# Three of sixteen loads of x issued as DMAs of 64, 13 and 51 rows in place of one of 128

## The chip, the core and the metric

The kernel runs on one core of a Trainium2 chip. TensorE multiplies into PSUM, VectorE (DVE) and ScalarE (ACT) read PSUM and write SBUF, and SyncE (SP) issues every DMA. All DMAs share the core's 16 DMA engines. The metric is the time on the device in microseconds, the median of several runs.

## The reference

For 2048 batch rows, each with 32 fields of 64 numbers, every pair (i, j) of fields with i < j, 496 pairs in all, has its own 64 x 64 matrix W. The left field is multiplied by it, and the product is multiplied element by element with the right field:

```python
idx_i, idx_j = np.triu_indices(F, k=1)
vi = inputs[:, idx_i, :]
vj = inputs[:, idx_j, :]
vidots = jnp.einsum('bpd,pde->bpe', vi, W)
return vidots * vj
```

The input x is 2048 x 32 x 64 (16.8 MB), W is 496 x 64 x 64 (8.1 MB) and the output y is 2048 x 496 x 64 (260 MB), all in float32.

## The kernel before

The batch is cut into 16 tiles of 128 rows, one row to a partition of SBUF. All of W is loaded once and stays in `w_sb`. A tile of x has 2,048 numbers (8,192 bytes) in each row and lies in one of four buffers of `x_sb` (`X_BUFS`), tile t in buffer t mod 4.

The 496 pairs of a tile are worked in 31 fills of 16 pairs. One fill takes one of four slots of PSUM (`SLOTS`). TensorE turns x into `x_t` in two parts of 16 fields (`transposes`), ACT copies what was turned, and then TensorE multiplies the left fields with W into the slot (`multiply`). DVE multiplies the slot with the right fields, which it reads from `x_sb` directly, and writes into `ring`. The order of turns and fills is the list `ORDER`: the first part of tile t+1 is turned after fill 23 of tile t, the second part after fill 4 of the tile itself. PE waits for the load of a tile ahead of the turn of its first part.

`ring` has three places (`RING`), each for a chunk of 124 pairs, a quarter of a tile. A chunk is stored by one DMA of 128 rows with 7,936 numbers (31,744 bytes) each, so there are four stores to a tile and 64 in all. DVE may write a place again when the store of the chunk three earlier has landed (`wait_for_ring`, semaphores `stored`).

SP runs one queue in program order: the first parts of x and W, then the tiles 1 to 3 of x, then tile by tile the four stores. Before each store it waits until DVE has written the chunk (`freed`). After every second tile it issues two loads of x, those of the tiles three and four ahead: after tile 5 those of 8 and 9, after tile 7 those of 10 and 11, after tile 9 those of 12 and 13 (`load_x`, L149). A load counts up the semaphore `x_loaded` of its buffer.

Of the kernel before, what the change touches and what calls it, by code (L numbers as in the profile page):

```python
# [9 lines left out]
ROWS = 128  # L10
# [9 lines left out]
X_BUFS = 4  # L20
X_BATCH = 2
HEAD = 17
W_GROUPS = (0, 2, 5, 9, 13, 17, 21, 26, FILLS)

# [33 lines left out]
def runs(lo, hi, cuts):  # L60
    at, out = lo, []
    while at < hi:
        end = min(hi, first_pair(LEFT[at] + 1), (at // cuts + 1) * cuts)
        out.append((at, end))
        at = end
    return out
# [14 lines left out]
def parts_for(tile, fill):  # L81

    last_field = LEFT[(fill + 1) * FILL - 1]
    return [PLACE["turn", tile, part] for part in X_PARTS if part[0] <= last_field]


def entry(field, half):


    return field // 2 + (F // 2 if field % 2 != half else 0)  # L90


def bilinear_kernel(nc, x, w, y):
# [3 lines left out]
    with ExitStack() as ctx:  # L97
        place = (nc.sbuf_base + 63) // 64 * 64

        def sbuf(name, shape, dtype):  # L100
            nonlocal place
            size = 4
            for n in shape[1:]:
                size *= n
            place += size
            return nc.alloc_sbuf_tensor_at(name, shape, dtype, offset=place - size)
# [5 lines left out]
        x_sb = sbuf("x_sb", [ROWS, X_BUFS, F * D], fp32)  # L112
# [4 lines left out]
        def sem(name):  # L117
            return ctx.enter_context(nc.semaphore(name))

        x_loaded = [sem(f"x_loaded{b}") for b in range(X_BUFS)]  # L120
        x_head_loaded = sem("x_head_loaded")
        w_loaded = [sem(f"w_loaded{g}") for g in range(len(W_GROUPS) - 1)]
        ident_zero = sem("ident_zero")
# [7 lines left out]
        def in_ring(place, pairs):  # L131
            return ring[:, place * D:(place + pairs) * D]

        def in_psum(slot, lo, hi):
            at = lo % FILL * D
            return psum[:, slot, at:at + (hi - lo) * D]
# [5 lines left out]
        @block.sync  # L142
        def _(sp):
            def load_w(g):
                lo, hi = W_GROUPS[g] * PIECE, W_GROUPS[g + 1] * PIECE
                sp.dma_start(w_sb[:, lo:hi], w[:, lo:hi]).then_inc(w_loaded[g], 16)

            def load_x(tile):
                sp.dma_start(x_sb[:, tile % X_BUFS, :], x[tile, :, :]).then_inc(x_loaded[tile % X_BUFS], 16)  # L149

            def store(tile, c):
                last = ((c + 1) * CHUNK - 1) // FILL
                by_vector = PLACE["products", tile, last]
                sp.wait_ge(freed[by_vector % SLOTS], by_vector // SLOTS + 1)
                r = (tile * STORES + c) % RING
                sp.dma_start(y[tile, c, :, :], in_ring(r * CHUNK, CHUNK)).then_inc(stored[r], 16)

            sp.dma_start(x_sb[:, 0, 0:HEAD * D], x[0, :, 0:HEAD * D]).then_inc(x_head_loaded, 16)
            load_w(0)
            sp.dma_start(x_sb[:, 0, HEAD * D:], x[0, :, HEAD * D:]).then_inc(x_loaded[0], 16)  # L160
            for g in range(1, len(w_loaded)):
                load_w(g)
            for tile in range(1, X_BUFS):
                load_x(tile)
            for tile in range(TILES):
                for c in range(STORES):
                    store(tile, c)

                if (tile + 1) % X_BATCH == 0:
                    for later in range(tile + 1 - X_BATCH + X_BUFS, min(tile + 1 + X_BUFS, TILES)):  # L170
                        load_x(later)
            for r in range(RING):
                sp.wait_ge(stored[r], 16 * len(range(r, TILES * STORES, RING)))

        @block.tensor
        def _(pe):
            def transposes(slot, buf, part):

                for at, field in enumerate(range(part[0], part[1], 2)):
                    turn = nc.tensor.transpose(psum[:, slot, at * ROWS:(at + 1) * ROWS],  # L180
                                               x_sb[:, buf, field * D:(field + 2) * D], ident[:, :])

                turn.then_inc(filled[slot], 2)

            def multiply(slot, fill):
                halves = [runs(fill * FILL + h * BANK_PAIRS, fill * FILL + (h + 1) * BANK_PAIRS, BANK_PAIRS)
                          for h in range(2)]
                for together in zip_longest(*halves):
                    for h, run in enumerate(together):
                        if run is None:  # L190
                            continue
                        lo, hi = run
                        rows = slice(h * D, (h + 1) * D)
                        col = (fill * BANK_PAIRS + lo % BANK_PAIRS) * D
                        product = nc.tensor.matmul(in_psum(slot, lo, hi), x_t[rows, entry(LEFT[lo], h), :],  # L195
                                                   w_sb[rows, col:col + (hi - lo) * D], start=True, stop=True)
                        if hi % BANK_PAIRS == 0:
                            product.then_inc(filled[slot], 1)

            seen = [0] * SLOTS  # L200

            def wait_for_freed(slot, times):
                if times > seen[slot]:
                    seen[slot] = times
                    pe.wait_ge(freed[slot], times)

            pe.wait_ge(ident_ready, 1)
            for n, (kind, tile, which) in enumerate(ORDER):
                slot = n % SLOTS
                wait_for_freed(slot, n // SLOTS)  # L210
                if kind == "products":
                    if tile == 0 and which in W_GROUPS:
                        pe.wait_ge(w_loaded[W_GROUPS.index(which)], 16)
                    for part in parts_for(tile, which):
                        wait_for_freed(part % SLOTS, part // SLOTS + 1)
                    multiply(slot, which)
                else:
                    if tile == 0 and which[0] == 0:
                        pe.wait_ge(x_head_loaded, 16)
                    elif tile == 0 or which[0] == 0:  # L220
                        pe.wait_ge(x_loaded[tile % X_BUFS], 16 * (tile // X_BUFS + 1))
                    transposes(slot, tile % X_BUFS, which)

        def wait_for_fill(engine, n):
# [65 lines left out]
```

## Time and profile before

| | |
|---|---|
| Median of 3 runs | 683.03 us (682.97 to 683.04) |
| The profiled execution | 683.09 us |
| Its span, first to last instruction | 681.3 us |
| PE busy | 582.5 us, 85% |
| DVE busy | 598.3 us, 88% |
| ACT busy | 98.0 us, 14% |
| DMA queue of the kernel | 98.4% of 16 engines' span |
| Moved | 285.43 MB, mean 419 GB/s |

Busy times are those of the profiled execution and share its span. The busy time of PE is that of pipelined matmuls whose ends are modelled. The share of the DMA queue is a mean over the 16 engines and the whole span, so it doesn't tell whether all of them have work until the end. A landing is the moment at which the last engine has finished its part of a DMA. Of a store that is issued at 266.21 us and lands 22.76 us later, the time includes what was queued ahead of it.

### The profile page before, as it was taken

The page shows a single profiled execution, that of the slowest core. Times are in us where ns is not written, and L with a number is a line of the kernel's source. Part 1 is how long each engine was busy: PE and PEld are TensorE (multiplying, and loading weights), DVE is VectorE, ACT ScalarE, POOL GpSimd, SP SyncE. Part 2 cuts the span into 40 slices and gives each one's busy share as a digit, 9 for nine tenths or more (in the row PEclk, how much of TensorE's full clock was granted, in tenths as well). Part 3 has the DMA queues.
Part 4 walks back from the last instruction along what each step waited for, and adds up shares of the span by engine and source line. Part 5 has one row for each costly group of instructions (what it writes and reads, how often), then busy time and mean ns, then how long its engine had stood idle before and what let it go on. Part 6 is the DMA issues. An engine that isn't in the chain of part 4 may idle for free.

```text
span 681.3 us, 7571 instructions
## 1 busy us (share of the span) xinstructions
PE 582.5 (85%) x3136; PEld 325.7 (48%) x3136; DVE 598.3 (88%) x992; ACT 98.0 (14%) x97; POOL 0.7 (0%) x6
## 2 busy tenths in 40 slices
PE   4979999799887999799996999969998699899960
PEld 3555554545446454364543645445454545445430
DVE  2989999699988999799997999979999799999990
ACT  2111110111110111110111102011110111103000
POOL 0000000000000000000000000000000000000000
PEclk9989999799997999989998999989999899999995
DMA  8999999999999999999999999999999999999995
GB/s 342 435 431 433 428 434 432 423 440 428 429 425 434 429 439 413 427 432 426 436 392 434 434 426 427 395 422 440 422 428 390 439 425 420 422 420 424 415 425 242
DMA packets 12850, 285.43 MB, mean 419 GB/s; under 512 B 1424, under 2 KB 1424, under 8 KB 1936
## 3 DMA queue, kind: packets, MB, share of 16 engines
q1 hardware_dynamic: 12816, 284.96, 98.4%
q8 instruction: 24, 0.39, 0.2%
q14 instruction: 10, 0.08, 0.0%
HBM read 24.90 MB, written 260.05 MB: 418 GB/s over the span
## 4 chain that ended last, share of the span: by engine, by line
DMA 64%; DVE 27%; PE 5%; issue 1%; ACT 0%; DVEq 0%
DMA y<-ring 63%; DVE ring L261 27%; PE psum L195 5%; DMA x_sb<-x 1%; PE psum L180 0%; ACT x_t L245 0%; ACT x_t L243 0%; ACT x_t L244 0%; DVEq L232 0%; DVEq L97 0%
## 5 line engine op out<-in xcount | busy, mean ns | idle before, releaser
L261 DVE TENSOR_TENSOR ring<-psum,x_sb 128x256 f32<-128x256 f32 (+14 forms) x992 | 598.3, 685 | 64.5 <-DMA y<-ring 47.5
L195 PE MATMUL psum<-w_sb,x_t 64*128 64x512 f32 (+7 forms) x2880 | 546.8, 499 | 68.9 <-DVE ring L261 53.5
L195 PEld LDWEIGHTS psum<-w_sb,x_t 64*128 64x128 f32 x2880 | 297.6, 192 | 300.5 <-DVE ring L261 237.7
L243 ACT COPY x_t<-psum 128x1024 f32<-128x1024 f32 x32 | 32.4, 1012 | 531.0 <-PE psum L180 531.0
L180 PEld LDWEIGHTS psum<-ident,x_sb 128*128 128x128 f32 x256 | 28.1, 143 | 32.5 <-DVE ring L261 26.8
L180 PE MATMUL psum<-ident,x_sb 128*128 128x128 f32 x256 | 35.8, 284 | 7.4 <-DMA x_sb<-x 5.4
L244 ACT COPY x_t<-psum 64x1024 f32<-64x1024 f32 x32 | 32.3, 1008 | 0.4
L245 ACT COPY x_t<-psum 64x1024 f32<-64x1024 f32 x32 | 32.1, 1003 | 0.4
L243 ACT ACT_TABLE_LOAD x1 | 1.3, 1283 | 0.7 <-PEq L283 0.7
L269 POOL TENSOR_SCALAR_AFFINE_SELECT ident<-ident 128x128 f32<-128x128 f32 x1 | 0.3, 292 | 0.2 <-POOL ident L267 0.2
L267 POOL MEMSET ident<- 128x128 f32 x1 | 0.2, 204 | 0.3 <-POOLq L283 0.3
L283 POOL MEMSET const-bfloat16-1.0<- 128x1 bf16 x1 | 0.1, 101 | 0.0
L283 POOL MEMSET const-uint8-127<- 128x1 uint8 x1 | 0.1, 101 | 0.0
L283 POOL MEMSET const-float32-0.0<- 128x1 f32 x1 | 0.1, 98 | 0.2 <-issue 0.2
L283 POOL MEMSET const-float32-1.0<- 128x1 f32 x1 | 0.1, 98 | 0.0
## 6 DMA issues: line engine op xcount, KB each, us to landing
y<-ring SPq DMA_DIRECT2D x64, 3968.0 KB, 18.0
x_sb<-x SPq DMA_DIRECT2D x15, 1024.0 KB, 22.1
w_sb<-w SPq DMA_DIRECT2D x4, 1024.0 KB, 12.4
w_sb<-w SPq DMA_DIRECT2D x2, 1280.0 KB, 18.9
w_sb<-w SPq DMA_DIRECT2D x1, 768.0 KB, 7.7
x_sb<-x SPq DMA_DIRECT2D x1, 544.0 KB, 4.5
w_sb<-w SPq DMA_DIRECT2D x1, 512.0 KB, 5.6
x_sb<-x SPq DMA_DIRECT2D x1, 480.0 KB, 6.3
```

Of the source, the lines that this page charges most:

```text
L180: turn = nc.tensor.transpose(psum[:, slot, at * ROWS:(at + 1) * ROWS], x_sb[:, buf, field * D:(field + 2) * D], ident[:, :])
L195: product = nc.tensor.matmul(in_psum(slot, lo, hi), x_t[rows, entry(LEFT[lo], h), :], w_sb[rows, col:col + (hi - lo) * D], start=True, sto ...
L243: nc.scalar.copy(x_t[:, same, :], turned)
L244: nc.scalar.copy(x_t[0:D, other, :], turned[D:ROWS])
L245: nc.scalar.copy(x_t[D:ROWS, other, :], turned[0:D]).then_inc(freed[n % SLOTS], 1)
L261: last = nc.vector.tensor_tensor(in_ring(at + lo - first, hi - lo), in_psum(n % SLOTS, lo, hi), right_factors(tile, lo, hi), ALU.mult)
L267: nc.gpsimd.memset(ident[:, :], 0.0).then_inc(ident_zero, 1)
L269: nc.gpsimd.affine_select(out=ident[:, :], in_=ident[:, :], compare_op=ALU.not_equal, fill=1.0, base=0, pattern=[[-1, ROWS]], channel_mult ...
L283: nc = bacc.Bacc("TRN2", target_bir_lowering=False, num_devices=1)
```

## The change

The loads of tiles 8, 10 and 12 are issued as three DMAs of consecutive rows, 0 to 63, 64 to 76 and 77 to 127, on the same queue and with the same semaphore. The number that PE waits for counts the DMAs of all loads into the buffer so far. All other loads, all stores and all instructions of the other engines stay.

```diff
+X_PARTED = (8, 10, 12)
+X_CUTS = (0, 64, 77, ROWS)
...
+def x_rows(tile):
+
+    cuts = X_CUTS if tile in X_PARTED else (0, ROWS)
+    return list(zip(cuts, cuts[1:]))
...
             def load_x(tile):
-                sp.dma_start(x_sb[:, tile % X_BUFS, :], x[tile, :, :]).then_inc(x_loaded[tile % X_BUFS], 16)
+                for lo, hi in x_rows(tile):
+                    sp.dma_start(x_sb[lo:hi, tile % X_BUFS, :], x[tile, lo:hi, :]).then_inc(
+                        x_loaded[tile % X_BUFS], 16)
...
-                        pe.wait_ge(x_loaded[tile % X_BUFS], 16 * (tile // X_BUFS + 1))
+                        dmas = sum(len(x_rows(t)) for t in range(tile % X_BUFS, tile + 1, X_BUFS))
+                        pe.wait_ge(x_loaded[tile % X_BUFS], 16 * dmas)
```

In SP's queue before the change, from the stores of tiles 4 and 5 to those of tiles 8 and 9, the pairs of loads stand between groups of eight stores (partitions x numbers in each row):

```order
L156 DMA y<-ring 128x7936 x8
L149 DMA x_sb<-x 128x2048 x2
L156 DMA y<-ring 128x7936 x8
L149 DMA x_sb<-x 128x2048 x2
L156 DMA y<-ring 128x7936 x8
```

The same stretch of the queue with the change:

```order
L168 DMA y<-ring 128x7936 x8
L160 DMA x_sb<-x 64x2048
L160 DMA x_sb<-x 13x2048
L160 DMA x_sb<-x 51x2048
L160 DMA x_sb<-x 128x2048
L168 DMA y<-ring 128x7936 x8
L160 DMA x_sb<-x 64x2048
L160 DMA x_sb<-x 13x2048
L160 DMA x_sb<-x 51x2048
L160 DMA x_sb<-x 128x2048
L168 DMA y<-ring 128x7936 x8
```

Three smaller DMAs stand where the first load of a pair stood. The second load of the pair and the stores keep their places.

## Rows read from the trace of the kernel before

**Rows 1.** The page's slices: DMA busy tenths and GB/s in 40 slices.
```profile
DMA  8999999999999999999999999999999999999995
GB/s 342 435 431 433 428 434 432 423 440 428 429 425 434 429 439 413 427 432 426 436 392 434 434 426 427 395 422 440 422 428 390 439 425 420 422 420 424 415 425 242
```
**Rows 2.** The page's packets and its queue: packets, MB, share.
```profile
DMA packets 12850, 285.43 MB, mean 419 GB/s; under 512 B 1424, under 2 KB 1424, under 8 KB 1936
...
q1 hardware_dynamic: 12816, 284.96, 98.4%
...
HBM read 24.90 MB, written 260.05 MB: 418 GB/s over the span
```
**Rows 3.** The page's DMA issues: number, KB each, median us to landing.
```profile
y<-ring SPq DMA_DIRECT2D x64, 3968.0 KB, 18.0
x_sb<-x SPq DMA_DIRECT2D x15, 1024.0 KB, 22.1
```
**Rows 4.** The page's chain that ended last, by line.
```profile
DMA y<-ring 63%; DVE ring L261 27%; PE psum L195 5%; DMA x_sb<-x 1%; PE psum L180 0%; ACT x_t L245 0%; ACT x_t L243 0%; ACT x_t L244 0%; DVEq L232 0%; DVEq L97 0%
```
**Rows 5.** Waits: us in total, times, longest us.
```profile
DVE ring L261 <- DMA y<-ring: 47.5, 29, 5.0
...
PE psum L180 <- DMA x_sb<-x: 5.4, 1, 5.4
```
**Rows 6.** Waits of SyncE's queue.
```profile
SPq L156 <- DVE ring L261: 620.0, 64, 15.5
```
**Rows 7.** The chain from 45 to 101 us: start us, us, what.
```profile
45.69 17.25 DMA y<-ring
...
63.03 9.31 DVE ring L261 x13
...
72.41 9.29 DVE ring L261 x16
...
83.28 17.11 DMA y<-ring
```
**Rows 8.** The chain from 576 to 643 us.
```profile
576.42 18.05 DMA y<-ring
...
623.97 18.84 DMA y<-ring
```
**Rows 9.** Two long stretches: us, engines busy, PEclk, DMA share, GB/s.
```profile
50.00:100.00 50.00, 48.30 (x276) 26.65 (x275) 49.73 (x86) 9.07 (x9) 0.00 (x0) 1.00 1.00 432
...
335.00:650.00 315.00, 280.31 (x1502) 153.05 (x1500) 289.25 (x478) 45.35 (x45) 0.00 (x0) 0.98 1.00 422
```
**Rows 10.** The last microseconds, in the same columns.
```profile
670.00:673.00 3.00, 0.00 (x0) 0.00 (x0) 0.00 (x0) 0.00 (x0) 0.00 (x0) 0.50 1.15 497
673.00:674.00 1.00, 0.00 (x0) 0.00 (x0) 0.00 (x0) 0.00 (x0) 0.00 (x0) 0.50 0.15 64
674.00:675.00 1.00, 0.00 (x0) 0.00 (x0) 0.00 (x0) 0.00 (x0) 0.00 (x0) 0.50 0.07 32
...
679.00:680.00 1.00, 0.00 (x0) 0.00 (x0) 0.00 (x0) 0.00 (x0) 0.00 (x0) 0.50 0.07 32
```
**Rows 11.** The chain around the loads of tiles 8 and 9.
```profile
246.79 18.01 DMA y<-ring
...
266.21 22.76 DMA y<-ring
...
290.47 4.01 PE psum L195 x11
...
299.80 18.18 DMA y<-ring
```
**Rows 12.** Line L149's issues (ns min/median/max), and their time to landing.
```profile
L149 SPq DMA_DIRECT2D x_sb<-x x15: 433/917/1275, 6.4 to 503.8; - x15
...
DMA to landing us min/median/max: 19.9/22.1/27.5
```
**Rows 13.** SyncE's timeline around 256 and 338 us: start us, us, what.
```profile
255.99 2.39 SPq L149 DMA_DIRECT2D x_sb<-x  x2
...
338.24 1.81 SPq L149 DMA_DIRECT2D x_sb<-x  x2
```

## The prediction

> **What bounds the kernel now.** I read the slices of the page first: the 16 DMA engines are 0.9 or more busy in every slice but the first and the last, at 413 to 440 GB/s in most [rows 1]. The reader should see that almost nothing is idle there. Then the queues: 284.96 MB pass through one queue, and 260.05 MB of all are written to HBM [rows 2], which is y; the loads of x are 15 DMAs of 1 MB and two smaller ones beside 64 stores of 3,968 KB [rows 3]. The chain that ended last lies 63% in y<-ring [rows 4]. The waits say the same from the other end: DVE waited 47.5 us in all for a store to leave its ring place, while PE waited for a load of x once, 5.4 us at the start [rows 5], and SyncE stood 620.0 us waiting for DVE [rows 6]. So the transfers set the time, with DVE close behind them.
>
> A store is complete only when the last of the 16 engines is through with its share, so the next question is whether the 16 keep pace. They don't. Early, one landed store of the chain (45.69 + 17.25 = 62.94 us) and the one four stores later (83.28 + 17.11 = 100.39 us) are 37.45 us apart, 9.36 us a store [rows 7]; the two rows of 9.3 us between them are one ring chunk of DVE work each, and the two stores already queued make it four. Late, 594.47 us and 642.81 us have three chunks of DVE work between them and so lie five stores apart: 9.67 us each [rows 8]. A store is 128 rows of 31,744 bytes, so 9.36 us is 434 GB/s over 16 engines. Yet from 335 to 650 us the engines moved 422 GB/s on average, where from 50 to 100 us they moved 432 [rows 9]. The end shows who is late: from 674 us on the DMA share is 0.07 at 32 GB/s, where 1/16 is 0.0625 and 32 GB/s is one packet of 31,744 bytes in the microsecond: a single engine works, and goes on so for about 7 us after the other 15 [rows 10]. The end of the kernel is that engine's last packet. I call it the late engine.
>
> How far the others can get ahead has a bound. After a store lands, 10.8 us pass (266.21 + 22.76 = 288.97 to 299.80 us) until the store that takes its place is issued [rows 11]; two stores, 19.3 us of the late engine's time, are queued when it lands. An engine 7 to 8 us ahead therefore runs dry. By the cadences the others gain 0.31 us a store. With a gap that opens near 100 us they are some 5 us ahead at 256 us (16 stores) and at the bound near 330 us. From there they idle instead: (434 - 422) / 434 x 315 us = 8.7 us for a mean engine; without the late one's own slower pace (3% of 315 us over 16 = 0.6), spread over 15, it is 8.6 us each, in 31 stores 0.28 us a store.
>
> **The change, part by part.** Three loads are cut in three. Bytes, tiles, DVE's waits and all stores stay.
>
> *Issue.* Six more issues on SyncE, each 0.43 to 1.28 us, 0.92 in the median [rows 12]: 1.8 us more per cut load, 2.6 at most. The two loads at 255.99 us took 2.4 us of SyncE, and the next store is issued at 266.21 us, when DVE is through with it [rows 11, 13]. So 7.8 us of waiting hide it: cost 0; without that cover 5.5 us in all.
>
> *Arrival.* A load of x lands in 19.9 to 27.5 us [rows 12] and is issued two tiles ahead; two tiles are 82.2 us, from one pair of loads to the next [rows 13]. PE's wait for the new count ends when the last part has landed. Behind it stand PE's transposes, ACT's copies, and the products of the next tile. Even 10 us more in landing costs 0; beyond the cover every microsecond would count in full.
>
> *Where the rows go.* This is the term that matters. The 89 DMAs before (64 + 17 + 8) explain all 12,816 packets of the queue [rows 2]: 89 x 128 whole rows, and 89 x 16 small ones, the 1,424 under 512 B. So a row goes as one packet, each DMA signals from 16 engines, and 128 rows are 8 an engine. How 64, 13 or 51 rows are dealt no row shows. With whole rows there are two ends. As evenly as can be: 4, then 0 or 1, then 3 or 4 rows, 7 to 9 in place of 8. In equal shares, to as many of the 16 engines as divide the count: 16 x 4, 13 x 1, 3 x 17. If each DMA begins at the same first engine, three engines then get 22 rows, ten get 5 and three get 4. I take equal shares, since every DMA of this trace has them; the other end stays as a rival.
>
> The Trainium skill agrees with the choice: in "DMA: Bandwidth & Descriptors", the section on why a DMA increments its semaphore by 16, the engine count is the largest up to 16 that divides the slowest dimension of both sides, and on SyncE's queue they are the lowest-numbered. The same page's latency section calls engines 7 and 15 usually the slower ones; no row here tells the late engine's number.
>
> *Price of a row.* A store with two loads queued ahead of it took 22.76 us to land, one without 18.01 [rows 11]: 4.75 us for 16 rows an engine, 0.297 us a row. Per cut load the three engines are 14 rows or 4.2 us later; the late engine, if it is one of the other 13, is 3 rows (0.89 us) or 4 rows (1.19 us) earlier.
>
> *The sum.* I follow both against the late engine's old schedule. Take a lead of 6.0 us for the three at 256 us, between the 5 of the cadences and the 7 of the end. First cut load: 6.0 - 4.2 = 1.8. Eight stores at 0.28 us regain 2.2 (they no longer idle): 4.0. Second: -0.2; regained: 2.0. Third, at about 420 us: -2.2, so now they are the last. The 24 stores of tiles 10 to 15 give back 6.7: they end 4.5 us ahead of the old end. The late engine ends 3 x 0.89 = 2.7 or 3 x 1.19 = 3.6 us ahead of it, less than 4.5, so it sets the end again. Does it run dry while stores wait for the three? After the third load it is 3.6 + 2.2 = 5.8 us ahead of them, under the 7 at which an engine is dry: no. The profiled execution took 683.09 us, for a span of 681.3; the median of the runs is 683.03. 683.09 - 2.7 = 680.4, 683.09 - 3.6 = 679.5. Ten engines would give the first and three the second; I take 680.0 between them, since no row says which.
>
> **The rivals.**
>
> *The late engine is one of the three.* For it: 3 in 16 by count, and no row excludes it. Then there is no lead to use up: 3 x 4.2 = 12.5 us, 695.6 us. This is the case on the other side, and it decides as soon as the 14 extra rows fall on that engine.
>
> *The three don't regain.* If lateness came from what an engine has queued and not from the engine, they would keep what they lose: 6.0 - 12.5 = -6.5, 689.6 us. Against it: 8.6 us of idle time each is in the 422 GB/s. The turning point: they must regain 12.5 - 6.0 + 2.7 = 9.2 us in 40 stores, 0.23 each; the idle row gives 0.28 (11.2 us), the cadences 0.31. The margin is 2.0 us, so one of the three that begins with less than the mean lead could end last, at 680 to 684.
>
> *Rows are dealt evenly.* Then nothing shows: one row more or less on the late engine in each is 3 x 0.3 = 0.9 us either way; 683.0.
>
> *The transfer is hidden anyway.* A load has 82 us to arrive, so its shape couldn't matter. Against it: the stores behind it on the same engines are on the chain and land 4.75 us later for two loads [rows 11]. It gives 683.0 too, and is counted with the case before.
>
> **How the numbers follow.** Equal shares with the late engine outside the three and again last: 0.60, at 679.0 to 681.5. The three regain too little: 0.11, from 680.5 to 689.6, with 0.02 of it still faster and 0.02 no change. The late engine among the three: 0.14. Nothing that shows: 0.13. Another cause: 0.02, half no change and half slower. The range 678.6 to 686.5 holds the first and fourth case and most of the second, 0.82. A measurement here tells about 0.2% (1.4 us) from no change: faster by more 0.62, within it 0.16, slower by more 0.22.
>
> **What the profile after would show.** The small packets count the engines: 95 DMAs with 16 signals each are 1,520, while three cut loads on 16, 13 and 3 engines are 1,424 + 3 x (32 - 16) = 1,472. From about 256 us the GB/s should dip behind each cut load and stand higher than before between them; stores behind the third cut load should land later than 22.76 us after issue, by some 2 to 4 us. At the end a single engine should again work alone, for a shorter time than 7 us. PE should wait for x only at the start. Wrong would be 1,520 small packets (dealt evenly); store landings later by 4 us with the first cut load at once, and a longer tail of one engine (the late one is among the three); or two or three engines in the tail (they don't regain).

## The result: slower by 0.25%

The changed kernel takes 684.88 us in the median of 10 runs (684.49 to 685.35), the kernel before on the same chip 683.12 us (682.95 to 683.55): a ratio of 1.0025 with a 95% interval of 1.0015 to 1.0035. The forecast was 680.0 us, faster by 0.45%. The profiled execution took 685.14 us, 2.05 us more than the one of before, and its span is 683.4 us against 681.3.

The page's slices and queue after the change, in the columns of [rows 1] and [rows 2]:

```profile
DMA  8999999999999999999999999999999999999997
GB/s 346 430 437 436 425 435 428 429 431 428 431 419 434 426 438 377 405 434 423 437 377 430 395 430 424 394 407 393 417 440 393 427 437 430 430 430 430 439 426 308
DMA packets 12898, 285.43 MB, mean 418 GB/s; under 512 B 1472, under 2 KB 1472, under 8 KB 1984
...
q1 hardware_dynamic: 12864, 284.96, 98.6%
```

There are 48 packets more than before, all of them small, and the small ones are 1,472: exactly 1,424 + 3 x (16 + 13 + 3 - 16). So 64, 13 and 51 rows run on 16, 13 and 3 engines, as forecast. The GB/s fall to 377 in the slices behind the first two cut loads (slices 16 and 21), and from about 547 us on, up to the last slice, they stand at 426 to 439 where they were 415 to 425 before.

The chain after the change, start and duration in us. Each of the rows with 22 to 27 us is the first store behind a pair of loads, each with 17 us a store without loads ahead of it:

```profile
266.50 25.04 DMA y<-ring
```
```profile
349.31 27.13 DMA y<-ring
```
```profile
415.51 17.08 DMA y<-ring
...
434.00 27.39 DMA y<-ring
...
462.80 17.30 DMA y<-ring
...
500.45 17.11 DMA y<-ring
...
518.97 22.58 DMA y<-ring
```

And the same places before, where [rows 11] has the first:

```profile
348.56 22.73 DMA y<-ring
```
```profile
411.42 18.00 DMA y<-ring
...
430.83 22.71 DMA y<-ring
...
493.63 18.02 DMA y<-ring
...
513.06 22.76 DMA y<-ring
```

The reader should add start and duration and compare the same store in both. Behind the first pair it lands at 291.54 us after the change and at 288.97 before: 2.57 us late. Behind the second, 376.44 against 371.29: 5.15. Just ahead of the third pair, 432.59 against 429.42: 3.17. Behind it, 461.39 against 453.54: 7.85. Ahead of the fourth pair, which is not cut, 517.56 against 511.65: 5.91; behind it, 541.55 against 535.82: 5.73. At the end 2.05 are left. The third cut load makes the landings 4.68 us later, and the second does the same: the last signal of the store ahead of it comes 0.48 us late (357.22 against 356.74), the store behind it 5.15. The first makes them only about 2.2 us later (the store ahead of it is 0.33 us late). Between the cuts a part is given back.

A landing tells only of the last engine. The trace also keeps the signal with which each of the 16 engines ends its share of a store, and so tells what the other engines did; where the text below gives the time of one engine, it is that signal.

The longest wait of DVE for a store is 9.8 us, where it was 5.0 [rows 5]:

```profile
DVE ring L274 <- DMA y<-ring: 50.0, 21, 9.8
...
PE psum L192 <- DMA x_sb<-x: 5.4, 1, 5.4
```

The wait of 9.8 us stands behind the third cut load. DVE's timeline there, with the idle time in brackets, and then the transfers in that place, in the columns of [rows 9]:

```profile
439.74 11.98 DVE L274 TENSOR_TENSOR ring<-psum,x_sb 128x768 f32<-128x768 f32 x19
461.48 4.94 DVE L274 TENSOR_TENSOR ring<-psum,x_sb 128x512 f32<-128x512 f32 x9 [9.76 <-DMA y<-ring]
```
```profile
455.00:460.00 5.00, 0.00 (x0) 0.00 (x0) 0.00 (x0) 0.00 (x0) 0.00 (x0) 0.60 0.98 425
460.00:463.00 3.00, 0.17 (x2) 0.17 (x4) 1.52 (x3) 0.00 (x0) 0.00 (x0) 0.50 0.30 127
```

For those 3 us the engines are 30% busy: three of 16 would be 0.19. The others have no work left, since the next store was issued only at 462.80 us, 1.4 us after the landing at 461.39. The packets show thirteen engines idle. The late engine is one of them: it ends its share of the last queued store at 462.12 us and twelve engines, it among them, begin the next between 463.64 and 463.78. The same place before, where DVE waited too, kept them at 0.91:

```profile
450.00:453.00 3.00, 0.00 (x0) 0.00 (x0) 0.00 (x0) 0.63 (x1) 0.00 (x0) 1.00 0.91 392
```

The end, to be held against [rows 10]:

```profile
677.00:678.00 1.00, 0.00 (x0) 0.00 (x0) 0.00 (x0) 0.00 (x0) 0.00 (x0) 0.50 0.88 381
678.00:679.00 1.00, 0.00 (x0) 0.00 (x0) 0.00 (x0) 0.00 (x0) 0.00 (x0) 0.50 0.23 95
679.00:680.00 1.00, 0.00 (x0) 0.00 (x0) 0.00 (x0) 0.00 (x0) 0.00 (x0) 0.50 0.22 95
680.00:681.00 1.00, 0.00 (x0) 0.00 (x0) 0.00 (x0) 0.00 (x0) 0.00 (x0) 0.50 0.22 95
681.00:682.00 1.00, 0.00 (x0) 0.00 (x0) 0.00 (x0) 0.00 (x0) 0.00 (x0) 0.50 0.08 32
```

95 GB/s are three packets of 31,744 bytes that begin in the microsecond and 32 GB/s one. A packet takes 1.18 us, so three a microsecond come from three or four engines. The signals tell which. A signal is a packet of 4 bytes, and in stretches as short as 0.05 us it shows as a share of 0.01 with 0 GB/s. The last two before, and then the last four after the change:

```profile
675.00:675.05 0.05, 0.00 (x0) 0.00 (x0) 0.00 (x0) 0.00 (x0) 0.00 (x0) 0.50 0.01 0
680.40:680.45 0.05, 0.00 (x0) 0.00 (x0) 0.00 (x0) 0.00 (x0) 0.00 (x0) 0.50 0.01 0
```
```profile
681.10:681.15 0.05, 0.00 (x0) 0.00 (x0) 0.00 (x0) 0.00 (x0) 0.00 (x0) 0.50 0.01 0
681.45:681.50 0.05, 0.00 (x0) 0.00 (x0) 0.00 (x0) 0.00 (x0) 0.00 (x0) 0.50 0.01 0
681.90:681.95 0.05, 0.00 (x0) 0.00 (x0) 0.00 (x0) 0.00 (x0) 0.00 (x0) 0.50 0.01 0
682.45:682.50 0.05, 0.00 (x0) 0.00 (x0) 0.00 (x0) 0.00 (x0) 0.00 (x0) 0.50 0.01 0
```

Before, the late engine ended 5.5 us after the next one and 6.5 to 6.9 us after the other fourteen. Now four engines work to the end. The last is the late engine, known by its packets, which take about 1.21 us up to 664 us where those of the others take 1.18. It ends 0.7, 1.1 and 1.5 us after the three that got 22 rows, and 4.0 us or more after the rest.

### The profile page after: what moved, and what is told of

Read it like the earlier page. It is cut to its first block, busy times and chain, and to the rows that moved or that the text cites. A ratio compares the mean times of both kernels' runs of the same rounds, so it can differ in the third digit from the quotient of the medians.

```text
span 683.4 us, 7577 instructions
## 1 busy us (share of the span) xinstructions
PE 583.5 (85%) x3136; PEld 329.1 (48%) x3136; DVE 596.8 (87%) x992; ACT 98.1 (14%) x97; POOL 0.7 (0%) x6
## 2 busy tenths in 40 slices
DMA packets 12898, 285.43 MB, mean 418 GB/s; under 512 B 1472, under 2 KB 1472, under 8 KB 1984
## 4 chain that ended last, share of the span: by engine, by line
DMA 56%; DVE 35%; PE 5%; issue 1%; ACT 0%; DVEq 0%
DMA y<-ring 55%; DVE ring L274 35%; PE psum L207 4%; DMA x_sb<-x 1%; PE psum L192 0%; ACT x_t L258 0%; ACT x_t L256 0%; ACT x_t L257 0%; DVEq L245 0%; DVEq L107 0%
## 5 line engine op out<-in xcount | busy, mean ns | idle before, releaser
L207 PEld LDWEIGHTS psum<-w_sb,x_t 64*128 64x128 f32 x2880 | 301.0, 194 | 299.4 <-DVE ring L274 235.5
```

## The experiments

Twelve kernels ran besides the change. All but one change only the list of the cut tiles and the places of the cuts. The ratio is to the kernel before on the same chip.

| | tiles | rows of the parts | us | ratio, 95% interval |
|---|---|---|---|---|
| the change | 8, 10, 12 | 64, 13, 51 | 684.88 | 1.0025 [1.0015, 1.0035] |
| two parts | 8, 10, 12 | 120, 8 | 685.53 | 1.0036 [1.0024, 1.0049] |
| even parts | 8, 10, 12 | 64, 16, 48 | 684.83 | 1.0024 [1.0016, 1.0033] |
| tile 8 only | 8 | 64, 13, 51 | 683.70 | 1.0007 [0.9998, 1.0016] |
| thirteens | 8, 10, 12 | 64, 13, 13, 13, 13, 12 | 687.54 | 1.0063 [1.0049, 1.0076] |
| seven engines | 8, 12 | 119, 9 | 690.14 | 1.0097 [1.0083, 1.0111] |
| columns | 8, 10, 12 | 128, 128, 128 | 683.82 | 1.0006 [0.9998, 1.0015] |
| halves | 8, 10, 12 | 64, 64 | 686.09 | 1.0049 [1.0035, 1.0063] |
| two cuts | 8, 10 | 64, 13, 51 | 683.81 | 1.0007 [0.9998, 1.0016] |
| four engines | 8, 12 | 68, 60 | 684.04 | 1.0015 [1.0003, 1.0027] |
| six engines | 8, 12 | 102, 26 | 692.07 | 1.0134 [1.0120, 1.0148] |
| later third | 8, 10, 14 | 64, 13, 51 | 684.79 | 1.0024 [1.0014, 1.0035] |
| middle | 8, 10, 12 | 32, 64, 32 | 684.66 | 1.0022 [1.0012, 1.0031] |

### First round: which engine is late, and do DMAs cost by their number?

My theory was the one of the prediction, with the three engines last for longer than I had worked out. The rivals were a cost for each DMA, and a late engine in another place.

**Two parts.**

```diff
-X_CUTS = (0, 64, 77, ROWS)
+X_CUTS = (0, 120, ROWS)
```

> Loads of tiles 8, 10 and 12 as 120 and 8 rows: in equal shares 15 engines with 8 rows each, then the first eight engines with one row more. The sixteenth engine gets none. If the late engine is the sixteenth, it is spared 24 rows x 0.297 us = 7.1 us, the others had more lead than that together with their idle time, so about 676 us. If the late engine is another, it gets 0 or 3 rows more: 683.1 to 684.0 us. If the number of DMAs alone costs (six instead of three), 0.9 us over before, 684.0 us.

It took 685.53 us, 2.3 more than before. The late engine is not the sixteenth: another engine's signal comes 8.8 us ahead of the last one behind the first cut, and that is the one without rows. And 9 rows instead of 8 explain only 0.9 us of the loss.

**Even parts.**

```diff
-X_CUTS = (0, 64, 77, ROWS)
+X_CUTS = (0, 64, 80, ROWS)
```

> The same three loads as 64, 16 and 48 rows: as many DMAs as in the change, but 4 + 1 + 3 = 8 rows on every engine. If the loss of the change comes from the dealing of rows, the time is that of before, 683.1 us. If it comes from nine DMAs in place of three (issue, signals), the time is that of the change, 684.9 us.

It took 684.83 us. With the same 8 rows on every engine the whole of the change's loss was there. So the theory that only the dealing of rows costs was refuted, and something about the parts themselves costs 1.6 us.

**Tile 8 only.**

```diff
-X_PARTED = (8, 10, 12)
+X_PARTED = (8,)
```

> Only the load of tile 8 is cut into 64, 13 and 51 rows. My theory is that three engines become last, and that the late engine runs dry only when cuts follow each other too fast: after one cut the three have 40 stores to regain, the late engine keeps what it was spared, 3 or 4 rows, 0.9 to 1.2 us: 681.9 to 682.2 us. Rival: each cut costs the same, a third of the 1.76 us of the change: 683.7 us.

It took 683.70 us. This is the rival's number, though its interval holds no change too, and my 681.9 to 682.2 was wrong: the late engine didn't come out ahead even after a single cut.

**Thirteens.**

```diff
-X_CUTS = (0, 64, 77, ROWS)
+X_CUTS = (0, 64, 77, 90, 103, 116, ROWS)
```

> The three loads as 64, 13, 13, 13, 13 and 12 rows: engines one to twelve get 9 rows, the thirteenth 8, the last three 4. No engine is overloaded by 14 rows. If the late engine is one of the last three, it is spared 12 rows, 3.6 us: 679.5 us. If it is one of engines four to thirteen, it gets 3 rows more and the time is 683.1 to 684.0 us.

It took 687.54 us, 4.3 more than before. The late engine is not among the last three, and even 3 rows more would explain only 0.9 us. A load in six parts of 64 to 12 rows costs more than one in three.

### Second round: number of DMAs, or the partitions that they reach?

A DMA of 64 rows writes 64 of the 128 partitions, with all 16 engines. My new theory: engines that write into few partitions at once wait for each other. The Trainium skill, "SBUF — State Buffer", section on the DMA port swizzle, says that partitions 0 to 63 lie on eight of sixteen ports and 64 to 127 on the other eight, "the trap". The next runs agree: with halves the engines spent 7.50 us on a pair of loads that took them 5.60 before, though no view shows a port.

**Columns.**

```diff
-X_CUTS = (0, 64, 77, ROWS)
+X_CUTS = (0, 11 * D, 22 * D, F * D)
...
-                    sp.dma_start(x_sb[lo:hi, tile % X_BUFS, :], x[tile, lo:hi, :]).then_inc(
+                    sp.dma_start(x_sb[:, tile % X_BUFS, lo:hi], x[tile, :, lo:hi]).then_inc(
```

> Loads of tiles 8, 10 and 12 cut into three DMAs by columns, 704, 704 and 640 numbers of all 128 rows: as many DMAs as with 64, 16 and 48 rows, and 8 rows an engine in each. If what 64, 16 and 48 rows lost (1.6 us) is that a DMA of few partitions reaches only some of the ways into SBUF, so that engines that load at the same time wait for each other, the columns cost nothing or little: 683.1 to 683.6 us. If each added DMA costs the engines 0.27 us, it is 684.8 us again.

It took 683.82 us, 0.4 over before, and its interval holds no change; it has as many DMAs as the even parts.

**Halves.**

```diff
-X_CUTS = (0, 64, 77, ROWS)
+X_CUTS = (0, 64, ROWS)
```

> The same loads as 64 and 64 rows: two DMAs, each in one half of the partitions. By a cost per added DMA: 3 x 0.27 = 0.8 us over before, 683.9 us. By partitions reached, all rows of the load go through one half at a time, so it loses as much as 64, 16 and 48 rows or more: 684.8 to 686 us.

It took 686.09 us: fewer DMAs than the even parts, and 2.7 us lost, just above the range that I had given.

**Middle.** This one ran last, and asks whether small blocks or few rows in a DMA would do the same.

```diff
-X_CUTS = (0, 64, 77, ROWS)
+X_CUTS = (0, 32, 96, ROWS)
```

> The loads of tiles 8, 10 and 12 as 32, 64 and 32 rows: 2 + 4 + 2 = 8 rows on every engine, nine DMAs, and the 64 rows in the middle are rows 32 to 95, half of them in each half of the partitions, where 64 and 64 rows had each DMA in one half. If what 64 and 64 rows lost (2.7 us) comes from the partitions that a DMA reaches, only the outer 32 + 32 rows still pay: about half, 684.4 to 684.9 us. If it comes from fewer rows in a DMA, from reading x in smaller blocks or from the number of DMAs, it is as much or more: 686 us and up.

It took 684.66 us, 1.4 over before: half of the loss of the halves, with half of the rows in DMAs that stay in one half of the partitions. The chain shows it at the first cut load, where before the store behind the pair took 22.76 us [rows 11]. For columns, middle, even parts and halves, in this order:

```profile
266.23 22.85 DMA y<-ring
```
```profile
266.98 23.15 DMA y<-ring
```
```profile
266.22 23.60 DMA y<-ring
```
```profile
266.53 23.75 DMA y<-ring
```

All four put 8 rows of 8 KB in all on every engine, and the landing comes 0.1, 0.4, 0.8 and 1.0 us later. The packets of the loads show it more directly. This is the time in us that the mean engine spent on the packets of a pair's two loads, for the same bytes each time:

| | first pair | second | third | fourth, uncut |
|---|---|---|---|---|
| before | 5.60 | 5.71 | 5.81 | 5.95 |
| columns | 5.61 | 5.66 | 5.85 | 5.87 |
| middle | 6.87 | 7.07 | 6.78 | 5.68 |
| even parts | 7.53 | 7.31 | 7.20 | 5.50 |
| halves | 7.50 | 7.20 | 6.90 | 5.68 |

So a DMA that reaches all 128 partitions costs the engines the same in one piece or in three, and one that reaches fewer costs them more. Neither the number of DMAs nor smaller pieces of a row make it slower by themselves (columns), nor do fewer rows in a DMA: the middle has fewer in two of its three than the halves and lost less. Halves and even parts cost the engines about the same here, yet the halves took 1.1 us longer (in the profiled executions 0.4); these runs don't tell why.

**Two cuts.**

```diff
-X_PARTED = (8, 10, 12)
+X_PARTED = (8, 10)
```

> The change without tile 12: only the loads of tiles 8 and 10 are 64, 13 and 51 rows. My theory from the landings of the change: at the second cut the late engine is about where it was before, and only behind the third is it over 7 us ahead of the three and runs dry. Then two cuts cost next to nothing: 683.0 to 683.5 us, and the third costs the rest. Rival: every cut costs alike, 0.6 us: 684.3 us.

It took 683.81 us, 0.4 over before where the rival wanted 1.2. So the cuts do not cost alike. Each against before on its own chip, one cut cost 0.47 us, two 0.42 and three 1.76: nothing is added by the second, and 1.3 by the third. The time is 0.3 us above my range. DVE's timeline behind the second cut load, and the transfers there, show that engines began to run dry here already, which I had put at the third:

```profile
377.41 2.88 DVE L274 TENSOR_TENSOR ring<-psum,x_sb 128x512 f32<-128x512 f32 x5 [9.70 <-DMA y<-ring]
```
```profile
376.00:379.00 3.00, 0.25 (x2) 0.25 (x4) 1.59 (x3) 0.00 (x0) 0.00 (x0) 0.50 0.28 119
```

But by the signals the late engine was not among the dry ones: it kept its schedule within 0.2 us from here to the third pair. Only at that pair, which this kernel doesn't cut, did it lose 1.2 us: its rows of the second load took some 3.4 us in place of 2.5.

### Which engine is the late one

**Seven engines.**

```diff
-X_PARTED = (8, 10, 12)
-X_CUTS = (0, 64, 77, ROWS)
+X_PARTED = (8, 12)
+X_CUTS = (0, 119, ROWS)
```

> Loads of tiles 8 and 12 as 119 and 9 rows. In equal shares 119 rows are 17 rows on each of the first seven engines, and 9 rows one on each of nine. By the runs so far the late engine is one of the first eight (120 and 8 rows did not relieve it) and not one of the first three. If it is the eighth, it gets 1 row instead of 8, 4 us less over two cuts, and the cuts are 165 us apart, so the seven regain their 10 extra rows between: about 679.5 us. If it is the fourth to seventh, it gets 20 rows more in all: 689 us or more.

It took 690.14 us, 6.8 over before: 20 rows more on the late engine, 0.34 us each.

**Four engines**, with `X_CUTS = (0, 68, ROWS)`, and **six engines**, with `X_CUTS = (0, 102, ROWS)`, both for tiles 8 and 12.

> Loads of tiles 8 and 12 as 68 and 60 rows. In equal shares 68 rows are 17 on each of the first four engines and 60 are 4 on each of fifteen, so four engines have 21 rows and the next eleven 4. By the runs so far the late engine is the fourth, fifth, sixth or seventh. If it is the fourth: 13 rows more in each cut, 7.7 us and more, about 691 us. If it is the fifth to seventh: 4 rows less in each, and half of the partitions at a time against it: 682 to 684 us.

> Loads of tiles 8 and 12 as 102 and 26 rows: 17 rows on each of the first six engines, then 2 on each of thirteen, so six have 19 rows and seven 2. If the late engine is the seventh: 6 rows less in each cut, 680 to 682 us. If it is the fourth to sixth: 11 rows more in each, 6.5 us, about 690 us.

They took 684.04 and 692.07 us. With four engines loaded the loss is 0.8 us, with six it is 8.8 us for 22 rows more, 0.40 each. So the late engine is the fifth or the sixth of the 16, if every DMA begins at the same one. The signals of the store behind the first cut bear it out. With four engines loaded, four are last and the late engine is the fifth, 1.8 us ahead of the last; it keeps losing about 0.3 us a store to them until it is last itself. With six loaded, six stand 4.6 us and more behind the other ten, and the last of the six keeps the pace of 9.7 us a store: the late engine is one of them. The counts of small packets bear the equal shares out in these shapes as well: 102 and 26 rows on 6 and 13 engines, twice, are 1,424 + 2 x 3.

```profile
DMA packets 12856, 285.43 MB, mean 414 GB/s; under 512 B 1430, under 2 KB 1430, under 8 KB 1942
```

The Trainium skill's "DMA: Bandwidth & Descriptors" has engines 7 and 15 as usually the slower ones, in its section on latency and other measured facts. The Trainium skill ties its guess at a reason to DMAs that are issued from GpSimd, and here SyncE issues all of them. In these runs, numbered from 0, it is 4 or 5.

### Later third

```diff
-X_PARTED = (8, 10, 12)
+X_PARTED = (8, 10, 14)
```

> The change with its third cut moved from tile 12 to tile 14, so that 165 us lie between the second and the third in place of 82. My theory: the three regain 4.5 us in 16 stores in place of 2.2, so the late engine is some 6 us ahead of them at the most, not 8, and doesn't run dry: 683.2 to 684.0 us. Rival: each cut costs 0.6 us wherever it stands, 684.9 us as the change.

It took 684.79 us, 1.5 over before and nearly as much as the change, so the expectation was wrong. Its last microseconds say what I had left out:

```profile
678.00:679.00 1.00, 0.00 (x0) 0.00 (x0) 0.00 (x0) 0.00 (x0) 0.00 (x0) 0.50 0.22 95
679.00:680.00 1.00, 0.00 (x0) 0.00 (x0) 0.00 (x0) 0.00 (x0) 0.00 (x0) 0.50 0.22 95
680.00:681.00 1.00, 0.00 (x0) 0.00 (x0) 0.00 (x0) 0.00 (x0) 0.00 (x0) 0.50 0.15 63
```

By their signals four engines work to the end, and the late engine is the first of them to finish, 1.4 us ahead of the last. With only 16 stores left behind the last cut, at about 0.28 us each, the three haven't regained what they lost and set the end themselves. The late engine did not run dry, as expected, and ended 0.3 us earlier than in the kernel before. DVE waited 9.78 us behind the third cut here too, so wider spacing didn't prevent that wait:

```profile
541.51 5.00 DVE L274 TENSOR_TENSOR ring<-psum,x_sb 128x256 f32<-128x256 f32 x10 [9.78 <-DMA y<-ring]
```

No kernel was faster than before, and none of the runs points to one that would be. With equal shares on the lowest-numbered engines, the fifth or sixth is spared only by a part that runs on at most four, and the one kernel that has just that, 17 rows on each of four engines, lost 0.8 us.

## Why the prediction was wrong

**The dealing of rows was right.** 64, 13 and 51 rows run on 16, 13 and 3 engines (1,472 small packets), and the late engine is none of the three: it is the fourth from last behind the first cut, and its signals show 4 + 1 rows of the third cut load. Issue on SyncE cost nothing that shows: the columns kernel has six DMAs more and loses 0.4 us, which is not clear of no change. PE waited for x only at the start, 5.4 us as before.

**The step that failed first is the lead.** "Take a lead of 6.0 us for the three at 256 us." The store behind the first cut load lands 2.57 us late. With the price of 4.7 us that the next cuts show, the last of the three had a lead of about 2.1 us, or 2.4 if the 0.33 us by which the store ahead was late already are taken off. In the kernel before, the engine nearest to the late one was 2.3 us ahead of it at that store, while the mean of the 15 was 5.3 us at the store just ahead of the loads. I had taken the lead of the mean engine, from GB/s and from the end of the kernel, where all 15 had had 300 us to idle up to it; and even there the nearest was 5.5 us ahead and not 7. The landing of a store goes by the last of the three, not by their mean. I had named this as a margin of 2 us in the rival "the three don't regain"; the lead alone was 3.6 to 3.9 too large.

**The price of a row was too small.** 4.2 us for 14 rows was forecast; from 432.59 us to the store behind the third cut load the lag went from 3.17 to 7.85, 4.7 us, 0.33 us a row. And a term was missing: the same 8 rows an engine cost 0.4 to 1.0 us more in landing when a DMA reaches only a part of the partitions. I had said that the bytes stay and had looked only at where rows go among the engines, not at where they land in SBUF.

**The step that cost most is what the late engine gains.** I had it 3 x 0.89 = 2.7 to 3 x 1.19 = 3.6 us ahead of its old schedule. With 3 rows less in each cut load, it came 0.6 us ahead in all three together. Against the kernel before its signals are 0.33 us late ahead of the first cut and 0.47 behind it, 0.48 and 0.09 around the second, 0.02 and -0.34 around the third. The missing term is why: in the third cut load its 4 rows of the first part took 1.5 us, where 8 rows took 2.5 before.

**"Does it run dry: no" was wrong.** I worked out 5.8 us between the late engine and the three after the third cut, under the bound of 7. With the lead 3.9 us smaller and three prices 0.5 us higher it is above the bound: behind the third cut the late engine's signal comes 8.2 us ahead of the landing. The row at 460 to 463 us shows the transfers at 0.30. DVE waited 9.76 us for the landing at 461.39, and the next store is issued 1.4 us after it. The late engine stood idle from 462.12 to 463.64 us, 1.5 us, and went from 0.63 us ahead of its old schedule to 0.82 behind it. After the second cut twelve engines ran dry, but not the late one.

**And it lost again where nothing was cut.** At the fourth pair of loads, tiles 14 and 15, the late engine goes from 0.86 to 2.57 us behind its old schedule. About 1.1 of it is the second load, whose 8 rows took it some 3.5 us where they took 2.5 before; the prediction put nothing on an uncut pair. The other 0.6 is one slow store of 10.2 us. The kernel before has such a store as well, later, so that this part comes back, and 2.05 are left.

**The regaining was right.** From 5.15 us late behind the second cut the stores were 3.17 late six stores later, 0.33 each; from 7.85 they came to 5.73 in eight, 0.27 each, where I had 0.28. At the end the three were 0.7 to 1.5 us ahead of the late engine, so the late engine did set the end, as forecast. But it was then 2.05 us later than before and not 3 us earlier.

What stays open: why the fifth or sixth engine takes 3% longer for a store, and why the uncut pair cost it more. The signals are those of one profiled execution of each kernel, whose times differ by some tenths of a microsecond where nothing was changed. That rows into few partitions take longer is shown by the times of their packets; that the engines wait there for each other at the ways into SBUF is not, since no view shows the ports.

## What to carry to other kernels

When the transfers are the bound, count rows by engine and not bytes: a DMA of 51 rows on SyncE's queue used 3 of 16 engines, and in these runs one that doesn't reach all the partitions cost more than its share even when the rows are dealt evenly. A piece cut by columns over all 128 partitions cost next to nothing. And before spending the slack of engines that seem ahead, find the one with the least of it and what is issued only after its landing; a mean rate over the stretch tells neither. The signals of the single engines tell both.

## What the hardware showed beyond the question

One of 16 DMA engines, the fifth or the sixth, was slower in stores, 9.67 against 9.36 us for its 8 rows of a store [rows 7, 8]. It was not so all the time. In the kernel before, all 16 kept 9.36 us up to about 100 us, and in its last two stores the late engine took 9.4 us as well, 9.41 while the others still worked. The traces don't tell what makes the difference. In all the kernels that ran, the stores of tiles 2 and 3 land 9.7 us apart. Cut loads also made the times scatter more: the four engines' kernel ran from 682.89 to 687.21 us where before stayed within 682.92 and 683.96.
